# Self and wide attention in one block, and the ramps of the other stages rearranged

### What is the reference?

```python
x = x + L0_attn(layernorm(x))         # 16 heads of 8, rotary, causal softmax, Wo
x = x + L0_xattn(layernorm(x), ctx)   # wide cross attention: 16 heads of 64 over 77 keys, masked
x = x + L0_ffn(layernorm(x))          # quantize_e4m3(x) @ quantize_e4m3(weight).T + bias
x = x + L1_attn(layernorm(x))         # linear scan over the tokens, see below
x = x + L1_xattn(layernorm(x), ctx)   # narrow cross attention: 16 heads of 8 over 77 keys
x = x + L1_ffn(x)                     # rmsnorm, soft routing to 8 experts x 64 slots, gelu MLPs

# L1_attn:
g, v, d = x @ Wg + bg, x @ Wv + bv, x @ Wd + bd
x_scan = sigmoid(g) * tanh(v)
a = 0.001 + 0.998 * sigmoid(d)
h[t] = a[t] * h[t-1] + x_scan[t]
```

### What does the change do?

- Self and wide attention return their engine programs, and one block runs one after the other on each engine; TensorE waits on counters of the first where it reuses its banks or tiles. Two of the six transposes of wide weights move one step later, the steps that clip the linear weight one step earlier.
- The load block loads only batches 0 to 3 of `x`; the rest is loaded in the next block. The statistics of batches 4 to 15 move behind the second batch, and their scales one step later.
- In linear and scan the bias is added to `x` by GpSimd ahead of the product; the normalises of the scan run on ScalarE as one activation with scale and bias; the scan inputs are made by GpSimd in two operations; TensorE takes the transposes of `h` last in its step.
- In narrow cross attention the scale chain of batches 8 to 15 is dealt out over steps 2 to 5 and the one for routing, now over batches 0 to 7, over steps 13 to 16; the routing stage takes the other eight. GpSimd waits in the first three steps until VectorE has made the next normalise.

```diff
+    with nc.Block() as block:
+        @block.sync
+        def _(sp):
+            first.sync(sp)
+            second.sync(sp)
+        @block.tensor
+        def _(pe):
...
         def _(sp):
-            for g in range(4):
-                sp.dma_start(m.x[:, 4 * g:4 * g + 4, :], d.x[4 * g:4 * g + 4].rearrange("b t f -> t b f")).then_inc(m.s_x[g], 16)
+            sp.dma_start(m.x[:, 0:4, :], d.x[0:4].rearrange("b t f -> t b f")).then_inc(m.s_x[0], 16)
...
+        for g in range(1, 4):
+            sp.dma_start(m.x[:, 4 * g:4 * g + 4, :], d.x[4 * g:4 * g + 4].rearrange("b t f -> t b f")).then_inc(m.s_x[g], 16)
...
-            for t in range(N + 1):
+            for t in range(N):
                 v = NG * (t - 1)
-                if t == B + 1:
-                    stats_done(dve, m, "cross", AHEAD)
...
-                if t == 1:
-                    for step in range(2):
-                        scale_step(dve, m, B // 2, B, step)
...
-                if t == 1:
-                    for step in range(2, SCALE_STEPS):
-                        scale_step(dve, m, B // 2, B, step)
-                if t == B + 1:
-                    row_scale(dve, m, 0, AHEAD, rms=True)
+                if 2 <= t < 2 + SCALE_STEPS:
+                    scale_step(dve, m, B // 2, B, t - 2)
+                if B // 2 + 5 <= t < B // 2 + 5 + RMS_STEPS // 2:
+                    if t == B // 2 + 5:
+                        stats_done(dve, m, "cross", B // 2)
+                    for step in range(2):
+                        scale_step(dve, m, 0, B // 2, 2 * (t - B // 2 - 5) + step, rms=True)
...
+                if t < 3:
+                    wait(pool, s.xn, t + 2)
                 if valid(t):
                     for g in range(NG):
...
-        @block.sync
-        def _(sp):
+        def on_sync(sp):
...
+                if t == B + 3:
+                    turn_weights(4)
+                    turn_weights(5)
                 weigh(t - 3, 0)
...
                 if t == B + 2:
-                    for n in range(6):
+                    for n in range(4):
                         turn_weights(n)
...
-                if t == 2:
-                    for step in range(2):
-                        scale_step(dve, m, 4, B, step)
...
-                if t == 0:
-                    first_stats(dve, m, 4, B)
-                if t == 2:
-                    for step in range(2, SCALE_STEPS):
-                        scale_step(dve, m, 4, B, step)
+                if t == B + 1:
+                    dve.wait_ge(m.s_rest, m.all_rest)
+                    clip_step(dve, m, 0)
                 if t == B + 2:
+                    clip_step(dve, m, 1)
                     for n in range(3, 6):
                         wait(dve, s.turned, n + 1)
                         dve.tensor_copy(m.wT[:, n // 2, 4 * (n % 2):4 * (n % 2) + 4, :], turn_bank(n)).then_inc(s.turn_kept, 1)
-                    dve.wait_ge(m.s_rest, m.all_rest)
+                    clip_step(dve, m, 2)
                 rest(t - 2, 2)
                 top(t - 1, 2)
                 rest(t - 2, 3)
-                if B + 2 <= t < B + 5:
-                    clip_step(dve, m, t - B - 2)
+                if t == 1:
+                    first_stats(dve, m, 4, B)
+                if 2 <= t < 4:
+                    for step in range(2):
+                        scale_step(dve, m, 4, B, 2 * (t - 2) + step)
...
+        return Stage(s, on_sync, on_tensor, on_vector, on_gpsimd, on_scalar)
...
+            pe.wait_ge(before.turn_kept_act, 3)
+            wait(pe, before.turn_kept, (0, 2, 2, 3)[r])
             wait(pe, s.fold_kept, r - 1)
             wait(pe, s.fold_kept_act, r - 1)
...
             for r in range(4):
                 fold_weights(pe, r)
             pe.wait_ge(s.xn, 1)
+            pe.wait_ge(before.red, 2 * B)
             pe.transpose(XT, xn[:, 0, :], m.ident[:, :]).then_inc(s.xt, 1)
-            for n in range(3):
-                fold_keys(pe, n)
+            fold_keys(pe, 0)
+            pe.wait_ge(before.yc, B)
+            fold_keys(pe, 1)
+            fold_keys(pe, 2)
...
-    l = Sems(nc, ctx, "lin", "x8 xb xt xtc y yc yb res")
-    s = Sems(nc, ctx, "scan", "xn xt xtc pr thd th inp a h ht res")
+    l = Sems(nc, ctx, "lin", "x8 xb xt xtc y yc xbias res")
+    s = Sems(nc, ctx, "scan", "nb xn xt xtc pr thd thg th gate inp a h ht res")
...
+        nb = sb("nb", [128, B])
...
             for t in range(NS + 3):
+                if t < NS:
+                    wait(pe, s.xn, t + 1)
+                    wait(pe, s.xtc, t - 1)
+                    for i in range(G):
+                        ins = pe.transpose(pX[t % 2][:, i, :], xn[:, t % 2, i, :], m.ident[:, :])
+                    ins.then_inc(s.xt, 1)
+                k = t - 1
+                if inside(k, NS):
+                    if k == 0:
+                        pe.wait_ge(l.xtc, LS)
+                    wait(pe, s.xtc, k + 1)
+                    wait(pe, s.th, k - 1)
+                    for i, w in ((2, m.wd), (0, m.wg), (1, m.wvs)):
+                        pe.matmul(pG[k % 2][:, i, :, :], w[:, :], xnT[:, k % 2, :, :], start=True, stop=True).then_inc(s.pr, 1)
                 k = t - 3
                 if inside(k, NS):
...
+            def scan_rows(t):
+                wait(act, s.nb, 1 if t < NS // 2 else 2)
+                wait(act, s.xt, t - 1)
+                for i in range(G):
+                    b = G * t + i
+                    ins = act.activation(xn[:, t % 2, i, :], m.x[:, b, :], ACT.Identity, bias=nb[:, b:b + 1], scale=m.rstd[:, b:b + 1])
+                ins.then_inc(s.xn, 1)
...
-                    wait(act, l.yb, t - 2)
+                    wait(act, l.res, t - 2)
                     act.activation(y16[:, q, :, :], pY[q][:, :, :], ACT.Copy).then_inc(l.yc, 1)
+            scan_rows(0)
             for t in range(NS + 1):
+                if t + 1 < NS:
+                    scan_rows(t + 1)
                 if t < NS:
                     wait(act, s.xt, t + 1)
-                    wait(act, s.pr, t - 1)
+                    wait(act, s.pr, 3 * (t - 1))
                     act.activation(xnT[:, t % 2, :, :], pX[t % 2][:, 0:G, :], ACT.Copy).then_inc(s.xtc, 1)
                 k, q = t - 1, (t - 1) % 2
                 if inside(k, NS):
-                    wait(act, s.pr, k + 1)
-                    wait(act, s.inp, k - 1)
+                    wait(act, s.pr, 3 * k + 1)
                     wait(act, s.a, k - 1)
                     act.activation(th[:, q, 2, :, :], pG[q][:, 2, :, :], ACT.Tanh, bias=m.half_b[:, 1:2], scale=0.5).then_inc(s.thd, 1)
-                    act.activation(th[:, q, 0, :, :], pG[q][:, 0, :, :], ACT.Tanh, bias=m.half_b[:, 0:1], scale=0.5)
+                    wait(act, s.pr, 3 * k + 3)
+                    wait(act, s.inp, k - 1)
+                    act.activation(th[:, q, 0, :, :], pG[q][:, 0, :, :], ACT.Tanh, bias=m.half_b[:, 0:1], scale=0.5).then_inc(s.thg, 1)
                     act.activation(th[:, q, 1, :, :], pG[q][:, 1, :, :], ACT.Tanh, bias=m.vec[:, BV:BV + 1]).then_inc(s.th, 1)
         @block.gpsimd
         def _(pool):
             for t in range(LS):
-                q = t % 2
-                wait(pool, l.yc, t + 1)
-                wait(pool, l.res, t - 1)
-                pool.tensor_tensor(yb[:, q, :, :], y16[:, q, :, :], m.ffn_bias[:, :].unsqueeze(1).broadcast_to([128, LG, 128]),
-                                   ALU.add).then_inc(l.yb, 1)
+                rows = slice(LG * t, LG * t + LG)
+                wait(pool, l.x8, t + 1)
+                pool.tensor_tensor(m.x[:, rows, :], m.x[:, rows, :], m.ffn_bias[:, :].unsqueeze(1).broadcast_to([128, LG, 128]),
+                                   ALU.add).then_inc(l.xbias, 1)
             for k in range(NS):
+                q = k % 2
                 wait(pool, s.thd, k + 1)
                 wait(pool, s.h, k - 1)
-                pool.tensor_scalar(a[:, k % 2, :, :], th[:, k % 2, 2, :, :], 0.499, 0.5, ALU.mult, ALU.add).then_inc(s.a, 1)
+                pool.tensor_scalar(a[:, q, :, :], th[:, q, 2, :, :], 0.499, 0.5, ALU.mult, ALU.add).then_inc(s.a, 1)
+                wait(pool, s.thg, k + 1)
+                pool.tensor_scalar(th[:, q, 0, :, :], th[:, q, 0, :, :], 1.0, None, ALU.add).then_inc(s.gate, 1)
+                wait(pool, s.gate, k + 1)
+                wait(pool, s.th, k + 1)
+                pool.tensor_tensor(inp[:, q, :, :], th[:, q, 0, :, :], th[:, q, 1, :, :], ALU.mult).then_inc(s.inp, 1)
...
-            def scan_rows(t):
-                wait(dve, s.xt, t - 1)
-                for i in range(G):
-                    ins = normalise(dve, m, xn[:, t % 2, i, :], G * t + i)
-                ins.then_inc(s.xn, 1)
+            def shift(first, last):
+                dve.scalar_tensor_tensor(out=nb[:, first:last], in0=m.mv[:, first:last, 0], scalar=-1.0, in1=m.rstd[:, first:last],
+                                         op0=ALU.mult, op1=ALU.mult).then_inc(s.nb, 1)
...
```

(75 more changed lines are left out.)

### Where does the old version spend its time?

The page is one execution under the profiler, slowest core; times in us unless marked ns, Lnnn a source line. Parts: engine busy times, 40 slices in busy tenths (PEclk is TensorE's granted clock), DMA queues, the critical chain, the costliest instruction groups (busy, mean ns, idle before and its releaser), DMA issues. The chain is left out here.

```text
span 727.5 us, 14192 instructions
## 1 busy us (share of the span) xinstructions
PE 638.1 (88%) x4394; PEld 461.4 (63%) x4394; DVE 469.6 (65%) x1253; ACT 440.6 (61%) x1458; POOL 212.7 (29%) x374
## 2 busy tenths in 40 slices
PE   2799999869999999999285699999489989999988
PEld 1467676556566666767253488887256746677688
DVE  4778989875656666656887789888588841122133
ACT  1579998854665655667333599999167764422400
POOL 2335554410212212222202577775022210000000
PEclk9989999989999999999677799999699999999999
DMA  6300000002365645532000000000100001001102
GB/s 194 96 1 2 2 1 3 1 2 59 93 163 131 156 115 133 124 76 71 0 1 0 1 2 2 2 2 2 62 26 1 1 1 44 30 30 33 39 0 59
DMA packets 56240, 32.06 MB, mean 44 GB/s; under 512 B 2290, under 2 KB 54507, under 8 KB 56171
## 3 DMA queue, kind: packets, MB, share of 16 engines
q1 hardware_dynamic: 55451, 30.69, 16.3%
q10 hardware_dynamic: 720, 0.52, 0.2%
HBM read 20.07 MB, written 11.14 MB: 43 GB/s over the span
## 5 line engine op out<-in xcount | busy, mean ns | idle before, releaser
L758 ACT ACTIVATE self_prob<-self_pS,self_mx 128x128 f32<-128x128 f32 x256 | 74.0, 387 | 15.1 <-DVE self_mx L661 13.5
L1193 POOL TENSOR_TENSOR wide_prob<-wide_prob,wide_rec 128x385 f32<-128x385 f32 (+1 forms) x48 | 42.0, 875 | 138.3 <-DVE wide_rec L1122 138.3
L1668 DVE TENSOR_TENSOR eo<-ex_pE,b 64x512 f32 (+1 forms) x32 | 22.0, 689 | 90.3 <-PE ex_pE L1635 90.1
L1650 ACT ACTIVATE ex_hT<-ex_pH,ex_b 128x512 f32<-128x512 f32 x64 | 41.5, 688 | 54.8 <-DVE ex_b L1661 41.4
L1203 ACT ACTIVATE wide_prob<-wide_pS,wide_mx 128x77 f32<-128x77 f32 x256 | 61.3, 350 | 19.0 <-DVE wide_mx L1115 18.7
L474 ACT ACTIVATE cross_prob<-cross_pS,cross_mx 128x77 f32<-128x77 f32 x256 | 64.1, 366 | 10.8 <-DVE cross_mx L386 10.7
L1635 PEld LDWEIGHTS ex_pE<-w,ex_hT 128*128 128x128 f32 x512 | 58.3, 192 | 3.3 <-issue 3.3
L1635 PE MATMUL ex_pE<-w,ex_hT 128*128 128x128 f32 x512 | 58.3, 275 | 0.0
L1624 PE MATMUL ex_pH<-slotsT,w 128*128 (+1 forms) x128 | 56.2, 593 | 1.6 <-PEq L1443 1.6
L661 DVE TENSOR_REDUCE self_mx<-self_pS 128x4 f32<-128x512 f32 x64 | 43.7, 684 | 17.0 <-PE self_pS L566 16.9
L393 DVE SCALAR_TENSOR_TENSOR cross_p<-cross_pT,cross_p 77x512 f16<-77x512 f32 x64 | 43.8, 685 | 14.6 <-ACT cross_p L481 14.4
(11 more groups left out here) (269 smaller groups left out, 1581.5 us busy)
## 6 DMA issues: line engine op xcount, KB each, us to landing
wide_mixed<-wide_mixed_hbm SPq DMA_DIRECT2D x16, 576.0 KB, 4.3
wide_mixed_hbm<-wide_made SPq DMA_DIRECT2D x10, 512.0 KB
w<-in_L_ffn_w_dram SPq DMA_DIRECT2D x16, 256.0 KB, 2.9
wide_mixed_hbm<-wide_made SPq DMA_DIRECT2D x6, 384.0 KB
x<-in_x_dram SPq DMA_DIRECT2D x4, 256.0 KB, 4.4
out_dram<-cb_res SPq DMA_DIRECT2D x4, 256.0 KB, 2.3
wide_mixed_hbm<-wide_made SPq DMA_DIRECT2D x6, 128.0 KB
wide_mixed_hbm<-wide_made SPq DMA_DIRECT2D x7, 104.0 KB
```

The source lines that it names most:

```text
L758: ins = act.activation(prob[:, g, i, :], SC(v)[:, i, :], ACT.Exp, bias=mx[:, g, i:i + 1])
L1193: pool.tensor_tensor(heads(t, g), heads(t, g), rec[:, t % 2, own(g)].unsqueeze(2).broadcast_to([128, HEADS[g], C2]), ALU.mult).then_inc(s. ...
```

### How long did it take before?

| what | value |
|---|---|
| measured time, median of 3 | 728.89 us (727.14 to 729.52) |
| profiled execution, its own time | 729.26 us |
| its span | 727.5 us |
| busy in the span: PE, DVE, ACT, POOL | 638.1, 469.6, 440.6, 212.7 us |
| self attention starts | 10.1 us |
| wide cross attention starts | 161.2 us |
| linear and scan starts | 348.0 us |
| narrow cross attention starts | 395.9 us |
| routing starts | 522.6 us |
| statistics of rows 4 to 15 in the first stage, VectorE | 14.25 to 16.66 us |
| VectorE busy in 350 to 370 us | 18.8 us |
| the three tanh of a scan step, mean | 474, 467 and 476 ns |
| scan steps, first scan to last statistics | 371.97 to 395.4 us |
| four mask products of GpSimd from 402.08 us, together | 2.67 us |
| second pair of row maxima in narrow cross attention starts | 409.53 us |

### What did the forecast say?

The prediction took the ramps at the seams between stages, each a pipeline over 16 batches, as the bound: 2 + 1 + 3 + 4 + 6 + 5 = 21 us, less some 1 us, so 728.9 - 20 = 709 us, range 702 to 717.

### Faster or slower?

Faster: a run takes 1.5% less time than it did.

The changed kernel takes 719.06 us (median of 4, 715.61 to 721.70) against 729.2 us before, a ratio of 0.9849 with a 95% interval of 0.982 to 0.9879: 10 to 11 us faster, where 20 were forecast. The profiled execution has a span of 717.3 us against 727.5.

The account below looks back on a forecast made before the run.

Parts of the forecast that it names:

- six terms: Gains forecast over five seams: start 2 and 1, self to wide 3, linear and scan 4, cross start 6, cross end 5 us.
- that of linear and scan: Linear and scan: VectorE loses 8 us of work, ScalarE and GpSimd take over at 2.3 to 2.6 us a step; 4 us gained.
- that of the start of narrow cross attention: Cross start: GpSimd mask products hold a normalise and the scale chain; waiting and dealing out return about 6 of 7.4 us.
- the two of the start: Kernel start: 2 us from the wait before the first normalise, 1 us from statistics of rows 4 to 15 leaving batch two's path.
- the other two: Self to wide: folds without the barrier, 3 of 4 us; cross end: the 12-row scale chain dealt out earlier, 5 us.
- the 1 us that I subtracted for dealt-out steps: Deduction from the 21 us sum: dealt-out steps delay a busy VectorE, some 1 us.
- The fear that GpSimd's new operations hold VectorE for some 10 us: Scan, eight steps: with dealt-out steps also held in the cross ramp, some 3 us each, 732 us; slower given 0.02.

### Why the forecast of 709 us was wrong: the dealt-out chain was not hidden

The direction was right, faster. The size was not: the measured gain is 10 to 11 us, and the forecast of 20 was a sum of six terms: that of linear and scan and that of the start of narrow cross attention hold in the main, the two of the start were too high, and the other two fail. Taken with the 1 us that I subtracted for dealt-out steps, the terms come to this:

| term | forecast, us | measured, us |
|---|---|---|
| start, less of x loaded first, statistics later, up to the first row maximum | 3 | 2.6 |
| self attention and its seam to wide attention, from there to the first row maximum of wide attention | 3 | -1.2 |
| linear and scan | 4 | 4.0 |
| start of narrow cross attention, less its dealt steps, up to batch 3 | 6 less 1 | 4.4 |
| end of narrow cross attention, from batch 10 on | 5 | 0.5 |

**The end of narrow cross attention is the main miss.** I said that the scale chain of 6.07 us just ahead of the last reciprocal, dealt out over earlier steps, gives back 5 us, and I charged 1 us for all dealt-out steps together, with no row for it. Dealing it out moved the cost: the four periods, from one reciprocal to the next, that carry two steps each took 8.09, 7.63, 7.83 and 7.41 us, where the kernel before took 6.44, 6.44, 6.44 and 6.02 us. That is 5.6 us paid for 6.1 us saved at the tail, where the last two reciprocals were 10.01 us apart and are now 3.87. With this chain alone put back at the tail, the stretch from the reciprocal of batch 10 to routing took 39.01 us, with it dealt out 38.87 us. VectorE's busy share, some 8.5 to 9 of 10 us in this stage, looks like slack for such steps, but they stand at the end of a period, where VectorE goes from one operation to the next with no wait; its short waits for ScalarE, 0.51 and 0.22 us a period, stand elsewhere. With the same steps placed ahead of those two waits the four periods shrank by 2.04 us together.

**The start of narrow cross attention was right in its mechanism.** I said that GpSimd's mask products hold VectorE's normalise and the chain behind it. The measured gain is 6.2 us up to the reciprocal of batch 0, and 4.4 us at batch 3, since the steps dealt into the three periods between add 1.8 us. Without GpSimd's wait the normalise took 2.52 us again and 1.5 us of the 4.4 were lost; with the wait, but with the chain back in its old place, only 0.06 us. So the wait by itself brings nearly all of the 4.4 us, and the chain's new place counts only where the wait is missing. The Trainium skill, in "SBUF — State Buffer", section "Who interferes with whom", says that VectorE and GpSimd share a pair of ports under an exclusive lock, and that between a VectorE instruction in a mode that uses both pairs of its ports, which a `tensor_scalar` can enter, and one of GpSimd the second to issue is blocked for the whole instruction of the first. The trace agrees that it is a full stop (2.52 us in place of 0.34 for a normalise, which is a `tensor_scalar`), although here it lasted across four products of GpSimd and not one.

**The seam was wrong in sign.** I gave the merge of self and wide attention into one block 3 us, because TensorE could fold weights at once. It does so, 4.4 us earlier, but the second half of the folds needs VectorE's copies of the first, and VectorE still had statistics, two normalises and the slot operations ahead of them: TensorE waited 3.34 us. In the profiled execution the granted clock was also 0.57 from 148 to 156 us, where two other kernels with the same seam had 1.00 behind the same work of TensorE, and the folds behind the 3.34 us of idle time ran at 1.2 GHz, 2.04 us for 17 products that take 1.24 us at 2.4 GHz. With the two blocks restored and all else kept, the way from the last reciprocal of self attention to the first row maximum of wide attention was 25.43 us; merged it was 26.45 us in a run whose clock had not fallen early, and 28.27 us in the profiled one. With only the slot operations moved behind the copies it was 25.09 us. So in these profiles the merge by itself loses about 1 us, as its folds start their second half no later but at half the clock. This rests on one profile with two blocks; the kernel before, with two blocks too, had its folds at the lower level (2.26 us for 17 products), and the whole times with one block and with two (719.06 and 717.15 us) have ranges that overlap. No profile shows any of the 3 us as a gain of the merge. Where the 28.11 us of the kernel before fell to 25.43 us with two blocks, 1.7 us go with the clip steps and transposes that were moved out of the tail (the folds start 5.89 us behind the last reciprocal, where it was 7.55), and 1.0 us lie in the folds and behind them, which before ran in part at the lower clock.

Of the 1.2 us that self attention and the seam lose in the table, 0.4 us are lost in the first two batches (see the start) and some 0.2 us across the seam. Most of the rest lies between the last two reciprocals of self attention: they are 3.68 us apart where they were 2.92, and 3.43 us in the six other kernels, so that 0.5 us are left for the clip step and the moved transposes, which were not told apart, and 0.25 us go with the clock.

**The start was sized too high, linear and scan well.** I gave 2 us to the wait ahead of the first normalise and 1 us to the statistics of batches 4 to 15. The wait fell by 1.3 us and not by 2, since the chain on VectorE itself starts no earlier (at 4.00 us, where it was 4.09), and the statistics moved away gave 1.2 us more at the first row maximum. Not all of that stays: the statistics still take 2.41 us, now among the row maxima, and from the second batch on the lead is 2.2 us, in six other kernels with the same start 1.2 to 1.7 us. How much of the loss is theirs and how much the clock's stays open. Linear and scan went from 47.88 to 43.88 us as forecast. Its scan steps last 2.39 us, set by GpSimd's three operations, inside the 2.3 to 2.6 us that I gave for ScalarE and GpSimd, and the scale chains stayed, as I said; VectorE's busy time in the stage fell by 6.7 us, where I had 8. I had not said where in the stage the 4 us arise: 1.8 us of them come ahead of the first scan and 2.2 us in the scan steps. The fear that GpSimd's new operations hold VectorE for some 10 us found little: most pairs of scans take 0.89 us where they took 0.74, which hides in the wait for GpSimd.

In one sentence: about 4 us came from linear and scan, 4.4 us from letting GpSimd wait at the start of narrow cross attention and 2.2 to 2.6 us from the start of the kernel, and of the 9.7 us that are missing in the table most were a chain whose cost was moved from the tail into four full periods, and a barrier whose removal gained nothing at this place.

### What carries over to other kernels?

Dealing a serial chain out over the periods of a pipeline only moves its cost, unless each part stands right ahead of a wait that can hold it: here parts behind the waits were paid in full, and ahead of waits of 0.51 and 0.22 us some 2 of 5.6 us were hidden. The busy share of the engine doesn't tell this, the place of its waits in the timeline does. Before a barrier is taken away, follow the engine that starts earlier to its next wait: if that is for an engine which was late anyway, the early start becomes idle time, and in most of these profiles TensorE also worked at the lower clock behind it. Where GpSimd and VectorE meet in a ramp, making GpSimd wait for one short VectorE operation can be worth more than moving VectorE's own work.

### What did the runs show of the hardware?

A small VectorE operation beside mask products of GpSimd (0.67 us each) was held in two ways. Three operations of the chain took 0.62 us in place of 0.17, about one product each. A normalise took 2.52 us in place of 0.34, up to the end of four products in a row, and in the kernel before one chain operation took 2.95 us:

```profile
406.54 2.95 DVE L92 SCALAR_TENSOR_TENSOR rstd<-tmp,rstd 128x8 f32<-128x8 f32 x1
```

What decides between the two wasn't tried.

The granted clock of TensorE differed between executions of the same stage program: in the stretch from 148 to 156 us, ahead of the folds, it was 0.57 in the changed kernel and 1.00 in a kernel with the same seam, and the way from the last reciprocal of self attention to the first row maximum of wide attention took 28.27 us in the one and 26.45 us in the other. "TensorE: Matmul & The Clock Gate" of the Trainium skill, section "The HAM clock gate (the “warmup” mystery)", says that the clock has two levels and that when it switches varies from run to run, since what it follows is not tied to the start of the kernel; the profiles here agree. It makes one profile of a seam a poor measure of a change of 1 to 2 us, and the same seam in several kernels a better one.
